# Two-layer kernel on eight cores: the last pair's output quarters and block product in another form

## The chip, the cores and the metric

One Trainium2 chip, all 8 cores, one program on each of them with its own 1024 tokens. The metric is the device time of the slowest core in microseconds.

## What is computed

The input is 8192 tokens with 4096 features. Two layers follow one another, each on a layer-normed input and with a residual:

```
x = x + layernorm(x) @ (W1 * block_mask).T
x = x + layernorm(x) @ W2.T + b + lora(layernorm(x))
```

The mask has blocks of 32 x 32. `lora` routes each token to 2 of 8 experts of rank 16, scales and adds their outputs. The reference works in float32.

## The kernel before

Each core keeps its tokens transposed: features lie on the 128 partitions (32 tiles), tokens along the free axis. X holds the input, X1 the output of the first layer, both bf16. Weight tiles, one per 128 output features, come from HBM into four slots of W. The norm is not applied ahead of a product. The product is taken of the raw rows, and its result is mended: with r the token's inverse deviation (rbc) and m the negated mean (nbc), an output is (product + m * colsum) * r + bias + residual. The column sums come out of the products themselves, from columns of ones beside the tokens (cs1, cs2 at L775).

Most of both layers is multiplied with a Strassen-like scheme. Output tiles p and p + 16 make a pair (HT = 16 pairs). Output features, input features and tokens are each split in two, which gives 2 x 2 blocks, and seven block products in place of eight. The four output quarters of a pair are called c11, c22, c12 and c21: c11 is tile p with tokens 512 to 1023 (H1), c12 the same tile with tokens 0 to 511 (H2), c21 tile p + 16 with H1, c22 tile p + 16 with H2. The sums of blocks of X1 that the products need are held in T1 to T4 (L126 to L129), those of weights are made for each pair by VectorE (`weight_sums` L572, `weight_sum4` L587).

The second layer is the loop over p in each engine's program, in the order written by hand; the engines meet at semaphores only.

- TensorE (L1047 to L1139): product 1 into two banks, product 2 into banks 2 and 3, u2 and u3 added onto product 1's banks, product 5 and then c12's rest into bank c, and last c21's rest onto the two banks of `acc_a(p)` (L1130, L1131). It is 16 times `duo_data` (L933), two matmuls of 256 columns with the same weights, one for each token half and bank, and one more `duo_data` for the lora term (L1139); then sP4. For p = 15 the banks are 4 and 5.
- ScalarE (L409 to L446) copies product 1, u2, product 5 and u3 from PSUM when each is done.
- VectorE (L773 to L811): `own` makes each operation wait for the one before. For c22, c12 and c21 it adds the parts, then does nbc * cs + value (L796, L802, L808), times rbc (L766), plus bias plus X1 (L767, both in `finish`), and counts sY.
- SP (L278 to L290) waits for sY and issues the store of the quarter: c11 L280, c22 L283, c12 L285, c21 L287, 256 KB each. At the end it waits for all stores. Pairs of even and odd p have buffers of their own (L143 to L148); u2 is one buffer.
- POOL (L340 to L350) issues the weight loads, the last one of them some 50 us before the end.

Of the kernel before, what the change touches and what calls it, by code (L numbers as in the profile page):

```python
# [14 lines left out]
NT = 32  # L15
# [8 lines left out]
DB = D + 128  # L24
H1, H2 = slice(TH, T), slice(0, TH)
RT = TH + 8
EC = TH // 2 + 2
NXM = 12
PW = 4
NW = 2 * PW  # L30
# [4 lines left out]
def build_core_program():  # L35
# [10 lines left out]
    with ExitStack() as ctx:  # L46
# [211 lines left out]
        def halves(ap):  # L258
            return ap.rearrange("p (b c) -> p b c", b=2)

        def data(ap):
            return halves(ap)[:, :, 0:TH // 2]
# [11 lines left out]
        def prog_sync(y):  # L274
            y.dma_start(cst[:, 0:292], cst_in[:, 0:292]).then_inc(sCst, 16)
            y.wait_ge(sMq, 5)
            y.dma_start(cst[:, 292:580], cst_in[:, 292:580]).then_inc(sWr, 16)
            for p in range(HT):  # L278
                y.wait_ge(sY, 4 * p + 1)
                y.dma_start(yt_out[p][:, H1].rearrange("p (b c) -> p b c", b=2),  # L280
                            data(c11[p % 2])).then_inc(sSt[0][p % 2], 16)
                y.wait_ge(sY, 4 * p + 2)
                y.dma_start(yt_out[p + HT][:, H2], c22[p % 2]).then_inc(sSt[1][p % 2], 16)  # L283
                y.wait_ge(sY, 4 * p + 3)
                y.dma_start(yt_out[p][:, H2], c12[p % 2]).then_inc(sSt[2][p % 2], 16)  # L285
                y.wait_ge(sY, 4 * p + 4)
                y.dma_start(yt_out[p + HT][:, H1], c21[p % 2]).then_inc(sSt[3][p % 2], 16)  # L287
            for q in range(4):
                for par in range(2):
                    y.wait_ge(sSt[q][par], 16 * (HT // 2))  # L290

        def prog_pool(g):
            def load_mask(n):
# [154 lines left out]
        def prog_vector(v):  # L448
# [324 lines left out]
            for p in range(HT):  # L773
                q11, q22, q12, q21 = c11[p % 2], c22[p % 2], c12[p % 2], c21[p % 2]
                cs1, cs2 = q11[:, 2 * EC - 2:2 * EC - 1], u2[:, 2 * EC - 2:2 * EC - 1]  # L775
                if p == 0:
                    v.wait_ge(sL22, 1)
                else:
                    v.wait_ge(sP2, p + 1)
                v.wait_ge(sP1c, p + 1)  # L780
                v.tensor_tensor(halves(q11), halves(q11), duo(*acc_b), op=ALU.add).then_inc(sBf, 1)
                if p >= 1:
                    weight_sum4(p)
                v.wait_ge(sBf, p + 1)
                own(v.scalar_tensor_tensor(data(q11), halves(nbc[:, H1]), cs1, data(q11), op0=ALU.mult, op1=ALU.add))
                finish(data(q11), p, H1, halves)
                if 1 <= p < HT - 1:
                    weight_sums(p + 1)

                v.wait_ge(sU3c, p + 1)  # L790
                v.wait_ge(sP5c, p + 1)
                own(v.tensor_tensor(q22, q22, q12, op=ALU.add))
                if p == 0:
                    v.tensor_tensor(q22, q22, bank(7), op=ALU.add).then_inc(sLf, 1)
                    v.wait_ge(sLf, 1)
                own(v.scalar_tensor_tensor(q22, nbc[:, H2], cs2, q22, op0=ALU.mult, op1=ALU.add))  # L796
                finish(q22, p + HT, H2, flat)

                v.wait_ge(sP3, p + 1)
                v.tensor_tensor(halves(q12), data(u2), halves(bank(acc_c(p))), op=ALU.add).then_inc(sCf, 1)  # L800
                v.wait_ge(sCf, p + 1)
                own(v.scalar_tensor_tensor(q12, nbc[:, H2], cs1, q12, op0=ALU.mult, op1=ALU.add))  # L802
                finish(q12, p, H2, flat)

                v.wait_ge(sP4, p + 1)
                if p >= 2:
                    v.wait_ge(sSt[3][p % 2], 16 * (p // 2))
                v.scalar_tensor_tensor(halves(q21), halves(nbc[:, H1]), cs2, duo(*acc_a(p))[:, :, 0:TH // 2],  # L808
                                       op0=ALU.mult, op1=ALU.add).then_inc(sAf, 1)
                v.wait_ge(sAf, p + 1)  # L810
                finish(q21, p + HT, H1, flat)  # L811

        def prog_tensor(t):
# [233 lines left out]
            for p in range(HT):  # L1047
                i, j = NT + 1 + 2 * p, NT + 2 + 2 * p
                a, c = acc_a(p), acc_c(p)

                def row1(kt):
                    return W[:, i % NWB, 128 * kt:128 * (kt + 1)]

                def row2(kt):
                    return W[:, j % NWB, 128 * kt:128 * (kt + 1)]

                b1, b2 = row1(NT), row2(NT)

                t.wait_ge(sW[i % NWB], w_landed(i))
                if p == 0:  # L1060
                    t.wait_ge(mAf, HT - PW)
                elif p == 1:
                    t.wait_ge(sHw, 1)
                else:
                    t.wait_ge(sAf, p - 1)
                for kt in range(HT):
                    ins = duo_mm(a, row1(kt), X1[:, kt, TH:], kt == 0, False)
                ins.then_inc(sP1, 1)

                if p == 0:  # L1070
                    flip(1)
                    t.wait_ge(sAc, 1)
                else:
                    t.wait_ge(sBf, p)
                for kt in range(HT):
                    ins = duo_mm(acc_b, row1(HT + kt), X1[:, HT + kt, TH:], kt == 0, False)
                    if p == 0 and kt == 11:
                        broadcast(1, 0)
                if p >= 1:
                    ins = duo_data(acc_b, b1, hw[:, H1], False, True)  # L1080
                ins.then_inc(sP2, 1)

                t.wait_ge(sP1c, p + 1)
                t.wait_ge(sWs, 2 * p + 1)
                if p == 0:
                    t.wait_ge(sT2, 1)
                for kt in range(HT):
                    ins = duo_mm(a, S2[:, 128 * kt:128 * (kt + 1)], T2[:, kt], False, False)
                    if p == 0 and kt == 8:
                        broadcast(1, 1)  # L1090
                ins.then_inc(sU2, 1)

                if p == 0:
                    t.wait_ge(sCa, 8)
                elif p == 1:
                    t.wait_ge(sLf, 1)
                else:
                    t.wait_ge(sCf, p - 1)
                for kt in range(HT):
                    ins = one_mm(c, S1[:, 128 * kt:128 * (kt + 1)], T1[:, kt], kt == 0, False)  # L1100
                ins.then_inc(sP5, 1)

                t.wait_ge(sU2c, p + 1)
                t.wait_ge(sWs, 2 * p + 2)
                if p == 0:
                    t.wait_ge(sT3, 1)
                for kt in range(HT):
                    ins = duo_data(a, row2(kt), T3[:, kt], False, False)
                if p >= 1:
                    ins = duo_data(a, b2, hw[:, H2], False, False)  # L1110
                ins.then_inc(sU3, 1)

                t.wait_ge(sP5c, p + 1)
                t.wait_ge(sW4, p + 1)
                for kt in range(HT):
                    ins = one_mm(c, row1(HT + kt), X1[:, HT + kt, H2], False, False)
                    if p == 0 and kt == 12:
                        t.wait_ge(sCx, 1)
                        for tt in range(8):
                            ins = t.matmul(bank(4 + tt // 4)[:, 128 * (tt % 4):128 * (tt % 4 + 1)],  # L1120
                                           cexp[:, 128 * tt:128 * (tt + 1)], idb[:],
                                           start=(tt % 4 == 0), stop=(tt % 4 == 3), skip_group_check=True)
                        ins.then_inc(sCm, 1)
                if p >= 1:
                    one_mm(c, b1, hw[:, H2], False, True).then_inc(sP3, 1)

                t.wait_ge(sU3c, p + 1)
                if p == 0:
                    t.wait_ge(sT4, 1)
                for kt in range(HT):  # L1130
                    duo_data(a, row2(HT + kt), T4[:, kt], False, False)  # L1131
                if p == 0:
                    t.wait_ge(sHw, 1)
                    duo_data(acc_b, b1, hw[:, H1], False, True)
                    one_mm(c, b1, hw[:, H2], False, True).then_inc(sP3, 1)
                    one_mm(7, b2, hw[:, H2], True, True).then_inc(sL22, 1)
                    duo_data(a, b2, hw[:, H1], False, True).then_inc(sP4, 1)
                else:
                    duo_data(a, b2, hwd, False, True).then_inc(sP4, 1)  # L1139
# [89 lines left out]
```

## Time and profile before

| | us |
|---|---|
| runs shown: median of 3 (lowest to highest) | 954.91 (953.52 to 955.24) |
| the profiled execution | 957.95 |
| its span on the slowest core, core 2 | 956.4 |
| spans of the eight cores | 951.5 to 956.4 |
| PE, DVE, ACT, POOL busy | 895.6, 650.1, 141.0, 83.9 |

The profile is that of the slowest core, in us from its first instruction. PE is TensorE, PEld its weight loads, DVE VectorE, ACT ScalarE, SP SyncE, SPq the issuing of its DMAs. A row of a timeline begins with the start and the duration. L numbers are lines of the kernel. "out<-in" names tensors: pbanks is PSUM, fb and XE hold the output quarters of even and odd pairs (and fb u2), cst the bias, and the name X is also shown for X1 and MK for the lora operand. Matmuls are pipelined and their ends are modelled: the starts are what counts. Idle time of VectorE stands in square brackets with what ended it.

### The profile page before, as it was taken

How to read it: one execution, taken by the hardware profiler on the slowest of the kernel's cores; microseconds unless marked ns; L12 is line 12 of the kernel's file. 1: busy time of each engine (PE TensorE's matmuls, PEld its weight loads, DVE VectorE, ACT ScalarE, POOL GpSimd, SP SyncE). 2: the span in 40 equal slices, each digit the busy share in tenths (PEclk: the TensorE clock that was granted, in tenths of full speed). 3: DMA queues.
4: the chain of work that ended last, by engine and by line, in shares of the span. 5: the costliest groups of instructions: out<-in, count | busy, mean ns of one | idle time of the engine just before them, and what ended most of it. 6: DMA issues, size and time to landing. Idle time of an engine off the chain costs nothing.

```text
span 956.4 us, 16859 instructions; the slowest of 8 cores (951.5 to 956.4 us)
## 1 busy us (share of the span) xinstructions
PE 895.6 (94%) x6714; PEld 630.0 (66%) x6714; DVE 650.1 (68%) x874; ACT 141.0 (15%) x192; POOL 83.9 (9%) x123
## 2 busy tenths in 40 slices
PE   0659799989999999999999999999999999999997
PEld 0215566667766666677766777777777777777775
DVE  4012688888888888988873898655656566665564
ACT  0643000011101111111011220111111010100110
POOL 5200111001101100011000000000000000000000
PEclk9979999999999999999999999999999999999999
DMA  9999999999999999999955728677787777777741
GB/s 133 166 166 154 170 170 169 164 165 146 151 150 154 150 159 157 159 159 156 148 89 69 104 27 158 127 126 131 135 136 136 133 127 117 128 122 125 129 102 45
DMA packets 42973, 129.31 MB, mean 135 GB/s; under 512 B 2960, under 2 KB 7312, under 8 KB 42896
## 3 DMA queue, kind: packets, MB, share of 16 engines
q0 software_dynamic: 31344, 111.16, 78.9%
q1 hardware_dynamic: 11552, 17.08, 5.2%
q8 instruction: 54, 0.88, 0.4%
q14 instruction: 23, 0.19, 0.1%
HBM read 222.60 MB, written 16.78 MB: 250 GB/s over the span
## 4 chain that ended last, share of the span: by engine, by line
PE 72%; DVE 11%; DMA 7%; issue 5%; another core or an unknown queue 5%; DVEq 0%; POOL 0%; POOLq 0%
PE pbanks L939 21%; PE pbanks L930 14%; PE pbanks L929 14%; PE pbanks L934 8%; PE pbanks L935 8%; PE pbanks L819 7%; DMA W<-w_in 7%; DVE MK L460 2%; DVE fb L648 1%; DVE W L602 1%; DVE MK L461 1%; PE pbanks L839 1%; DVE W L491 1%; DVE MK L462 1%
## 5 line engine op out<-in xcount | busy, mean ns | idle before, releaser
L929 PE MATMUL pbanks<-X,W 128*128 128x258 bf16 x1096 | 245.0, 271 | 4.1 <-DVE fb L704 3.4
L930 PE MATMUL pbanks<-X,W 128*128 128x258 bf16 x1096 | 245.1, 274 | 0.0
L939 PE MATMUL pbanks<-X,W 128*128 128x512 bf16 x748 | 168.9, 379 | 0.0
L819 PE MATMUL pbanks<-X,W 128*128 128x344 bf16 x864 | 137.9, 318 | 23.6 <-DMA X<-xt_in 20.1
L934 PE MATMUL pbanks<-X,W 128*128 128x256 bf16 x648 | 144.6, 273 | 0.0
L935 PE MATMUL pbanks<-X,W 128*128 128x256 bf16 x648 | 144.5, 273 | 0.0
L819 PEld LDWEIGHTS pbanks<-X,W 128*128 128x128 bf16 x864 | 84.5, 100 | 72.7 <-issue 30.6
L939 PEld LDWEIGHTS pbanks<-X,W 128*128 128x128 bf16 x748 | 72.1, 98 | 78.9
L929 PEld LDWEIGHTS pbanks<-X,W 128*128 128x128 bf16 x1096 | 107.4, 98 | 20.2 <-issue 5.4
L930 PEld LDWEIGHTS pbanks<-X,W 128*128 128x128 bf16 x1096 | 104.9, 96 | 16.0
L460 DVE TENSOR_TENSOR MK<-MK 128x2048 bf16<-128x2048 bf16 x32 | 39.0, 1219 | 57.1 <-DMA MK<-mk_in 57.1
L934 PEld LDWEIGHTS pbanks<-X,W 128*128 128x128 bf16 x648 | 63.4, 98 | 17.0 <-issue 5.1
L581 DVE TENSOR_TENSOR MK<-W 128x2048 bf16<-128x2048 bf16 x16 | 19.6, 1225 | 79.0 <-DMA W<-w_in 79.0
L935 PEld LDWEIGHTS pbanks<-X,W 128*128 128x128 bf16 x648 | 63.4, 98 | 11.9
L382 ACT ACTIVATE fb<-X 128x1024 bf16<-128x1024 bf16 x32 | 33.7, 1054 | 247.9 <-DVE X L649 162.3
L939 PE MATMUL pbanks<-X,MK 128*128 128x512 bf16 x256 | 57.8, 379 | 0.0
L930 PE MATMUL pbanks<-X,MK 128*128 128x258 bf16 x256 | 57.7, 274 | 0.0
L929 PE MATMUL pbanks<-X,MK 128*128 128x258 bf16 x256 | 57.7, 271 | 0.0
L350 POOL DMA_DIRECT2D W<-w_in x32 | 22.9, 714 | 384.8 <-PE pbanks L939 294.0
L602 DVE TENSOR_TENSOR W<-W,mb 128x4096 bf16<-128x4096 bf16 x22 | 50.4, 2292 | 3.8 <-DVE mb L596 3.8
L296 POOL DMA_DIRECT2D MK<-mk_in x32 | 23.0, 720 | 323.1 <-DVE ms L466 319.7
L939 PEld LDWEIGHTS pbanks<-X,MK 128*128 128x128 bf16 x256 | 25.0, 98 | 26.9
(183 smaller groups left out, 1013.5 us busy)
## 6 DMA issues: line engine op xcount, KB each, us to landing
W<-w_in POOLq DMA_DIRECT2D x32, 1056.0 KB, 12.4
MK<-mk_in POOLq DMA_DIRECT2D x32, 1024.0 KB, 13.7
W<-w_in POOLq DMA_DIRECT2D x30, 1024.0 KB, 17.6
yt_out<-fb SPq DMA_DIRECT2D x40, 256.0 KB, 9.4
X<-xt_in POOLq DMA_DIRECT2D x16, 512.0 KB, 39.0
yt_out<-XE SPq DMA_DIRECT2D x24, 256.0 KB, 12.3
W<-w_in POOLq DMA_DIRECT2D x8, 256.0 KB, 52.7
W<-a_in POOLq DMA_DIRECT2D x1, 1024.0 KB, 10.6
```

Of the source, the lines that this page charges most:

```text
L296: g.dma_start(MK[:, n % 2, :], mk_in[tile_of(n)], max_dma_last_dim=8192).then_inc(sM[n % 2], 16)
L350: g.dma_start(W[:, i % NWB, :], w2_in[j // 2 + HT * (j % 2)], max_dma_last_dim=8448).then_inc(sW[i % NWB], 16)
L382: a.activation(sq[:, n % 2, :], X1[:, tile_of(n), 0:T], AF.Square).then_inc(sQ1, 1)
L460: own(v.tensor_tensor(m[:, 0:2048], m[:, 0:2048], m[:, 2048:4096], op=ALU.add))
L581: own(v.tensor_tensor(S1, a21, a22, op=ALU.add))
L602: v.tensor_tensor(w4, w4, mb[:, n % 2, :].rearrange("p (k j) -> p k j", j=4).unsqueeze(2) .broadcast_to([128, NT, 32, 4]), op=ALU.mult).th ...
L819: ins = t.matmul(piece(slot, c), lhs(i, kt), src[:, kt, PC * c:PC * (c + 1)], start=start, stop=stop, skip_group_check=True)
L929: t.matmul(bank(acc[0])[:, 0:EC], lw, row[:, 0:EC], start=start, stop=stop, skip_group_check=True)
L930: return t.matmul(bank(acc[1])[:, 0:EC], lw, row[:, TH // 2:TH // 2 + EC], start=start, stop=stop, skip_group_check=True)
L934: t.matmul(bank(acc[0])[:, 0:TH // 2], lw, row[:, 0:TH // 2], start=start, stop=stop, skip_group_check=True)
L935: return t.matmul(bank(acc[1])[:, 0:TH // 2], lw, row[:, TH // 2:TH], start=start, stop=stop, skip_group_check=True)
L939: return t.matmul(bank(acc), lw, row, start=start, stop=stop, skip_group_check=True)
```

## The change

For the last pair (p = 15) alone VectorE works out c12's, c22's and c21's terms m * colsum * r + bias + residual into buffers (`known`): for c12 and c22 in the buffers of pair 14, whose stores it waits for, for c21 in its own. When the products are there it multiplies them by r and adds these. TensorE runs the last block product first for the one half of the 512 tokens and then for the other, and counts sP4 after each; VectorE finishes and SP stores c21 in the same halves.

```diff
--- before.py
+++ after.py
@@ -24,7 +24,8 @@
 DB = D + 128
 H1, H2 = slice(TH, T), slice(0, TH)
 RT = TH + 8
-EC = TH // 2 + 2
+EH = TH // 2
+EC = EH + 2
 NXM = 12
 PW = 4
 NW = 2 * PW
@@ -284,10 +285,15 @@
                 y.wait_ge(sY, 4 * p + 3)
                 y.dma_start(yt_out[p][:, H2], c12[p % 2]).then_inc(sSt[2][p % 2], 16)
                 y.wait_ge(sY, 4 * p + 4)
-                y.dma_start(yt_out[p + HT][:, H1], c21[p % 2]).then_inc(sSt[3][p % 2], 16)
+                if p < HT - 1:
+                    y.dma_start(yt_out[p + HT][:, H1], c21[p % 2]).then_inc(sSt[3][p % 2], 16)
+            for h in range(2):
+                y.wait_ge(sY, 4 * HT + h)
+                y.dma_start(yt_out[NT - 1][:, TH + EH * h:TH + EH * (h + 1)],
+                            c21[1][:, EH * h:EH * (h + 1)]).then_inc(sSt[3][1], 16)
             for q in range(4):
                 for par in range(2):
-                    y.wait_ge(sSt[q][par], 16 * (HT // 2))
+                    y.wait_ge(sSt[q][par], 16 * (HT // 2 + (1 if q == 3 and par == 1 else 0)))
 
         def prog_pool(g):
             def load_mask(n):
@@ -787,6 +793,40 @@
                 if 1 <= p < HT - 1:
                     weight_sums(p + 1)
 
+                if p == HT - 1:
+                    def known(ap, cs, n, cols):
+                        own(v.scalar_tensor_tensor(ap, nbc[:, cols], cs, rbc[:, cols], op0=ALU.mult, op1=ALU.mult))
+                        own(v.scalar_tensor_tensor(ap, ap, bias[:, n:n + 1], X1[:, n, cols], op0=ALU.add, op1=ALU.add))
+
+                    known12, known22 = c12[0], c22[0]
+                    v.wait_ge(sSt[2][0], 16 * (HT // 2))
+                    known(known12, cs1, p, H2)
+                    v.wait_ge(sU2c, HT)
+                    v.wait_ge(sSt[1][0], 16 * (HT // 2))
+                    known(known22, cs2, p + HT, H2)
+                    v.wait_ge(sSt[3][1], 16 * (p // 2))
+                    known(q21, cs2, p + HT, H1)
+
+                    v.wait_ge(sU3c, HT)
+                    v.wait_ge(sP5c, HT)
+                    own(v.tensor_tensor(q22, q22, q12, op=ALU.add))
+                    own(v.tensor_tensor(q22, q22, rbc[:, H2], op=ALU.mult))
+                    v.tensor_tensor(q22, q22, known22, op=ALU.add).then_inc(sY, 1)
+
+                    v.wait_ge(sP3, HT)
+                    v.tensor_tensor(halves(q12), data(u2), halves(bank(acc_c(p))), op=ALU.add).then_inc(sCf, 1)
+                    v.wait_ge(sCf, HT)
+                    own(v.tensor_tensor(q12, q12, rbc[:, H2], op=ALU.mult))
+                    v.tensor_tensor(q12, q12, known12, op=ALU.add).then_inc(sY, 1)
+
+                    for h in range(2):
+                        v.wait_ge(sP4, HT + h)
+                        cols = slice(EH * h, EH * (h + 1))
+                        own(v.tensor_tensor(u2[:, cols], bank(acc_a(p)[h])[:, 0:EH],
+                                            rbc[:, TH + EH * h:TH + EH * (h + 1)], op=ALU.mult))
+                        v.tensor_tensor(q21[:, cols], q21[:, cols], u2[:, cols], op=ALU.add).then_inc(sY, 1)
+                    break
+
                 v.wait_ge(sU3c, p + 1)
                 v.wait_ge(sP5c, p + 1)
                 own(v.tensor_tensor(q22, q22, q12, op=ALU.add))
@@ -1127,6 +1167,14 @@
                 t.wait_ge(sU3c, p + 1)
                 if p == 0:
                     t.wait_ge(sT4, 1)
+                if p == HT - 1:
+                    for h in range(2):
+                        for kt in range(HT):
+                            t.matmul(bank(a[h])[:, 0:EH], row2(HT + kt), T4[:, kt, EH * h:EH * (h + 1)],
+                                     start=False, stop=False, skip_group_check=True)
+                        t.matmul(bank(a[h])[:, 0:EH], b2, hwd[:, EH * h:EH * (h + 1)],
+                                 start=False, stop=True, skip_group_check=True).then_inc(sP4, 1)
+                    break
                 for kt in range(HT):
                     duo_data(a, row2(HT + kt), T4[:, kt], False, False)
                 if p == 0:
```

## Rows read from the trace of the kernel before

**Rows 1.** The page: busy time, span share and count of TensorE's matmuls; chain by engine.

```profile
PE 895.6 (94%) x6714; PEld 630.0 (66%) x6714; DVE 650.1 (68%) x874; ACT 141.0 (15%) x192; POOL 83.9 (9%) x123
...
PE 72%; DVE 11%; DMA 7%; issue 5%; another core or an unknown queue 5%; DVEq 0%; POOL 0%; POOLq 0%
```

**Rows 2.** The chain of waits, 950 us to the end: start, duration, what.

```profile
950.93 0.12 PE pbanks L935
...
952.87 0.75 DVE XE L767
```

**Rows 3.** Timeline of TensorE's last products.

```profile
943.50 3.62 PE L939 MATMUL pbanks<-X,W 128*128 128x512 bf16 x16
946.95 0.38 PE L939 MATMUL pbanks<-MK,W 128*128 128x512 bf16 x1
947.17 0.27 PE L934 MATMUL pbanks<-X,W 128*128 128x256 bf16 x1
...
950.77 0.27 PE L935 MATMUL pbanks<-MK,W 128*128 128x256 bf16 x1
```

**Rows 4.** Windows: length, busy of each engine, granted clock, DMA share, GB/s.

```profile
945.00:950.00 5.00, 5.00 (x37) 3.51 (x36) 4.48 (x7) 0.00 (x0) 0.00 (x0) 1.00 0.14 54
```

**Rows 5.** Timeline of VectorE in the last pair.

```profile
936.51 0.75 DVE L767 SCALAR_TENSOR_TENSOR fb<-fb,cst,X 128x512 f32<-128x512 f32 x1
944.58 0.69 DVE L792 TENSOR_TENSOR XE<-XE 128x512 f32<-128x512 f32 x1 [7.32 <-ACT XE L433]
945.38 0.75 DVE L796 SCALAR_TENSOR_TENSOR XE<-nbc,fb,XE 128x512 f32<-128x512 f32 x1
...
947.03 0.75 DVE L767 SCALAR_TENSOR_TENSOR XE<-XE,cst,X 128x512 f32<-128x512 f32 x1
947.70 0.68 DVE L800 TENSOR_TENSOR XE<-fb,pbanks 128x512 f32<-128x512 f32 x1
...
950.14 0.75 DVE L767 SCALAR_TENSOR_TENSOR XE<-XE,cst,X 128x512 f32<-128x512 f32 x1
951.22 0.75 DVE L808 SCALAR_TENSOR_TENSOR XE<-nbc,fb,pbanks 128x512 f32<-128x512 f32 x1 [0.33 <-PE pbanks L935]
952.07 0.69 DVE L766 TENSOR_TENSOR XE<-XE,rbc 128x512 f32<-128x512 f32 x1
952.87 0.75 DVE L767 SCALAR_TENSOR_TENSOR XE<-XE,cst,X 128x512 f32<-128x512 f32 x1
```

**Rows 6.** Timeline of ScalarE: the copies of u2 and u3.

```profile
936.70 0.60 ACT L421 ACTIVATE fb<-pbanks 128x516 f32<-128x516 f32 x1 [6.72 <-PE pbanks L930]
...
943.81 0.60 ACT L433 ACTIVATE XE<-pbanks 128x512 f32<-128x512 f32 x1 [3.12 <-PE pbanks L935]
```

**Rows 7.** Timeline of SP: stores of pair 14 (two) and of pair 15.

```profile
924.47 0.33 SPq L283 DMA_DIRECT2D yt_out<-fb  x1
927.57 0.33 SPq L285 DMA_DIRECT2D yt_out<-fb  x1
...
950.96 0.33 SPq L285 DMA_DIRECT2D yt_out<-XE  x1
953.69 0.33 SPq L287 DMA_DIRECT2D yt_out<-XE  x1
```

**Rows 8.** DMA view from 953.5 to 957 us: 40 slices of 0.0875 us; the issue.

```profile
GB/s 0 0 0 0 0 0 0 0 0 0 0 164 328 374 374 398 374 374 398 188 24 0 0 0 0 0 0 0 0 0 0 0 0 0 0 0 0 0 0 0
...
yt_out<-XE SPq DMA_DIRECT2D x1, 256.0 KB, 2.4
```

**Rows 9.** Groups by form, VectorE: count, busy us, mean ns of one, idle before.

```profile
L531 DVE TENSOR_TENSOR fb<-fb,rbc 128x1024 f32<-128x1024 f32 x8 | 9.8, 1223 | 0.5
...
L463 DVE TENSOR_TENSOR MK<-MK 128x256 bf16<-128x256 bf16 x32 | 9.3, 292 | 3.3
```

**Rows 10.** DMA views from 904.5 to 906 us (c21, pair 13) and 0 to 3 us.

```profile
yt_out<-XE SPq DMA_DIRECT2D x1, 256.0 KB, 12.9
...
cst<-cst_in SPq DMA_DIRECT2D x1, 146.0 KB, 2.4
```

## The prediction

> **What bounds the kernel now.** I read the page first. TensorE is busy for 94% of the span and the chain that ended last lies on it for 72%, VectorE for 11% [rows 1]. As many weight loads as matmuls are counted, 6714 each: every matmul already has its own load [rows 1]. The change touches only the last pair of the second layer, so the average says little and I went on to the end of the chain of waits: its last pieces are the final matmul of TensorE at 950.93 and then VectorE's operations up to the one at 952.87 [rows 2]. Then TensorE's timeline of the last products [rows 3], the windows [rows 4], VectorE's and ScalarE's timelines [rows 5, 6], SP's issues [rows 7] and the DMA view of the last store [rows 8].
>
> What is to be seen: until 950 TensorE has no gap (5.00 us busy of 5.00, granted clock 1.00 of 2.4 GHz [rows 4]). Its last product, 34 matmuls of 256 columns, starts at 947.17, and its last matmul at 950.77: (950.77 - 947.17) / 33 = 0.109 us apiece [rows 3]. 0.45 us after that last start VectorE begins, at 951.22. Three operations over 512 tokens follow, at 951.22, 952.07 and 952.87, and end at 953.62: 2.40 us [rows 5]. SP issues the last store at 953.69 [rows 7], its data moves for some 0.85 us (from slice 11 to slice 20, of 0.0875 us each), it lands 2.4 us after the issue, at 956.1 [rows 8], and the span ends at 956.4. So behind the last matmul's start come 0.45 + 2.40 + 0.07 + 2.4 + 0.3 = 5.6 us in which no product runs. This tail is what the change can shorten; the 950 us ahead of it stay.
>
> **The change, part by part.**
>
> 1. *Six operations added ahead of the tail.* The terms without products of three output quarters are made by two scalar_tensor_tensor each, each waiting for the one before. VectorE's last operation of quarter c11 starts at 936.51, and the next one only at 944.58, after 7.32 us idle, released by ScalarE's copy of 943.81 [rows 5, 6]. A scalar_tensor_tensor of this size takes 0.75 us, and with the own wait the next starts 0.75 + 0.10 = 0.85 later (952.07 - 951.22) [rows 5]. Six run from about 937.2 to 937.2 + 6 x 0.85 = 942.3: hidden by the idle time, 2.3 us to spare. Without that cover they would cost 5.1 us. Their waits: the copy of u2 (936.70, 0.60 long [rows 6]) is there before the third. The stores of pair 14 whose buffers serve as scratch were issued at 924.47 and 927.57 [rows 7]; stores in this stretch, with no weight load left, land in 2.4 us like the last one [rows 8], so by 930. The slow one I found took 12.9 us, beside a weight load [rows 10], and would be there by 940.5: see the rivals. The store of pair 13 that wrote from c21 is that slow one, issued by 906, landed by 919.
>
> 2. *Quarter c22.* Before, four operations from 944.58, the last starting at 947.03 and ending at 947.78 [rows 5]. Now three tensor_tensor: the step from one to the next is 0.80 (944.58 to 945.38), so 944.58, 945.38, 946.18, end 946.87 (0.69 each). Its store is issued 0.9 us earlier; nobody waits for that at the end.
>
> 3. *Quarter c12.* Its first operation started at 947.70, behind c22, with the product done. The matmul it needs starts at 946.95 with 512 columns [rows 3]; by the 0.45 us behind a matmul of 256 columns and another 0.11 for the longer one it is ready at 947.51. So now 947.51, 948.31, 949.11, end 949.80, where before the last of four started at 950.14 and ended at 950.89 [rows 5].
>
> 4. *The last product in two halves.* The same 34 matmuls of 256 columns, the same number of loads. Before, two neighbours shared weights but loaded them twice all the same [rows 1], so I cost the order at nothing. The first half's last matmul starts at 947.17 + 16 x 0.109 = 948.91 and is there at 949.36; VectorE is free at 949.8 and does the half's two operations until 950.75. The second is there at 951.22, as before. New is that 17 neighbours in a row add onto the same columns of one bank, 0.109 us apart. The shortest such distance that I found is that of the 512-column matmuls, (946.95 - 943.50) / 16 = 0.216 us, without a stall [rows 3]. Bounds for the cost: nothing, and 34 x (0.27 - 0.109) = 5.5 us if each waited until its predecessor's modelled end (a 256-column matmul is shown as 0.27 us long). I take nothing, since the results of a matmul follow each other at the spacing of its columns; no reason is seen for a gain.
>
> 5. *Two half-size operations in place of three whole ones.* No f32 tensor_tensor with 256 elements is in the trace. 512 take 0.69 us and 1024 take 1.22 [rows 5, 9], a line of 0.53 per 512, so 256 give 0.69 - 0.27 = 0.43. The bounds are 0.29 (256 elements of bf16 [rows 9]) and 0.69 (no saving by size). I take the 0.43: it is the line through the two rows of the same type. From 951.22: 0.43 + 0.10 + 0.43 = 0.96, end 952.18, against 2.40: **1.44 us saved** (bounds 0.92 to 1.72).
>
> 6. *The last store at half size.* SP is free: the first half's store is issued at about 950.8 and takes 0.33 to issue [rows 7], and its data are gone before those of the second begin. The last one moves 128 rows of 1 KB in place of 2 KB. Half of the 0.85 us of data is 0.42. From below, a load of 146 KB, rows just over 1 KB, landed in 2.4 us like the 256 KB store [rows 10], that is nothing saved. I take **0.40 us**, nearer to the store's own data stretch, since the load also has to read HBM first.
>
> A rule here: the Trainium skill, DMA: Bandwidth & Descriptors, section Anatomy of one DMA, gives a DMA a fixed part of about 2.0 us and adds bytes / 436 GB/s. An estimate by this page of the Trainium skill would save 0.30 in place of 0.40, and the sum would be 1.74 in place of 1.84; for the 256 KB store it gives 2.6 us where [rows 8] show 2.4.
>
> Another speaks against halving. Two operations of 256 elements take 0.86 us by the line above where one of 512 takes 0.69: 0.17 more per cut [rows 5, 9]. It costs nothing here, since the first half runs before 951.22. The Trainium skill, VectorE: DVE Perf Modes, section The TRN2 errata, has the same as a rule: every instruction pays a fixed latency, so tiles of at least 512 elements are advised.
>
> The sum: 1.44 + 0.40 = 1.84 us. The profiled execution took 957.95 us with a span of 956.4, so 956.1 after. The median of the runs shown, 954.91, is 3.0 us lower (the range there is 953.52 to 955.24), and I carry the same difference over: 954.91 - 1.84 = **953.1**. About 0.2% (1.9 us) is what a measurement of this kernel can tell from no change, and the sum lies just under it.
>
> **The rivals.**
>
> *The small store is no faster* (the landing is all latency): 1.44 saved, 953.5. For it: the 146 KB load; against it: the 0.85 us in which data visibly move.
>
> *The halving gives nothing, only the terms worked out beforehand do.* VectorE would come too late to the first half, or a half-size operation would cost 0.69: 0.69 + 0.10 + 0.69 = 1.48 against 2.40, saving 0.92, so 954.0. Against it: 0.5 us of slack ahead of 951.22 and the line of [rows 9]. The scratch wait would make it late too: were pair 14's c12 store as slow as 12.9 us, the six operations would run from 940.5 to 945.6, c22's chain would end at 947.9, c12's at 950.2 and the first half at 951.1, just ahead of 951.22; a store slower than that begins to cost.
>
> *The change doesn't shorten what ends last*, as when another core's end or the host of waits behind the stores sets it: 954.9. Against it: the end of the slowest core's chain is just these operations [rows 2].
>
> *Slower: the neighbouring matmuls onto one bank stall.* Place: the last product. It decides from 1.84 / 34 = 0.054 us per matmul, and is slower by over 0.2% from (1.84 + 1.9) / 34 = 0.11, a spacing of 0.22. At the modelled length of 0.27 it costs 5.5 us: 954.9 + 5.5 - 1.84 = 958.6. For it: no row shows a distance under 0.216 onto the same columns. Against it: the 512-column stream runs at full rate though its matmuls too are shown longer (0.38) than their distance of 0.216 [rows 3], so a matmul starts on the same bank before its predecessor has ended.
>
> **How the numbers follow.** Forecast 0.78; store no faster 0.10; halving without effect 0.05; no effect at all 0.03; stall 0.04. The forecast's 1.84 against a bound of 1.9, with runs that scatter over 1.7 us, comes out as faster by over 0.2% about every second time (0.41), the rest within 0.2%; the slower store adds 0.03 to faster. Slower is the stall and 0.01 of scatter. That gives 0.44, 0.51 and 0.05. The range: from 1.84 + 0.3 (operations at 0.29) plus 1.1 of scatter of a median, 951.6, to a saving of 0.92 with 0.6 of scatter, 954.6; stall and the edges are left out.
>
> **What would show it.** Right: VectorE's six new operations between 937 and 942.5, the next one still released by ScalarE's copy; the last product's spacing 0.109; the first half's operations done before the last matmul; from the last matmul's start to VectorE's end 0.45 + 0.96 us in place of 2.85; half operations of 0.43; the last store landing in about 2.0 us. Wrong: a spacing over 0.11 in the last product, VectorE without idle time before the second half, half operations near 0.69, a landing of 2.4, or a store of the scratch buffers that VectorE waits for.

## The result, and the profile after

The changed kernel took 952.32 us, the median of 19 runs, and the kernel before 954.14 in as many on the same chips; the ratio is 0.998 (95% interval 0.9973 to 0.9987). The ratio leaves out the executions in which the cores of one die ran longer at a lower granted clock, four of the 19 for the changed kernel. A ratio of 0.998 is 1.9 us less, with 1.2 to 2.6 in the interval. The forecast was 1.84 us less and a time of 953.1, in a range from 951.6 to 954.6, with about even chances for falling inside or outside of 0.2%. The measured ratio lies on that bound. The forecast time started from a median of 954.91 of three executions; that kernel's median over 19 is 954.14, and this difference of 0.77 us is nearly all that separates 953.1 from 952.32.

TensorE's last products in the changed kernel (timeline; core 6, the slowest, span 949.7 us) answer to [rows 3]:

```profile
942.27 0.38 PE L979 MATMUL pbanks<-MK,W 128*128 128x512 bf16 x1
942.48 1.91 PE L1173 MATMUL pbanks<-X,W 128*128 128x256 bf16 x16
944.23 0.27 PE L1175 MATMUL pbanks<-MK,W 128*128 128x256 bf16 x1
944.34 1.91 PE L1173 MATMUL pbanks<-X,W 128*128 128x256 bf16 x16
946.09 0.27 PE L1175 MATMUL pbanks<-MK,W 128*128 128x256 bf16 x1
```

From 942.48 to 944.34 stand 17 matmuls of the first half: 1.86 / 17 = 0.109 us each, the spacing that the alternating order had. From the first to the last start the product takes 3.61 us, before 3.60. Adding 17 times in a row onto the same columns costs nothing.

VectorE's timeline of the same stretch answers to [rows 5]:

```profile
932.50 0.74 DVE L798 SCALAR_TENSOR_TENSOR fb<-nbc,fb,rbc 128x512 f32<-128x512 f32 x1
933.72 0.75 DVE L799 SCALAR_TENSOR_TENSOR fb<-fb,cst,X 128x512 f32<-128x512 f32 x1 [0.47 <-DVE fb L798]
934.72 0.75 DVE L798 SCALAR_TENSOR_TENSOR fb<-nbc,fb,rbc 128x512 f32<-128x512 f32 x1 [0.24 <-DVE fb L799]
...
937.35 0.75 DVE L799 SCALAR_TENSOR_TENSOR XE<-XE,cst,X 128x512 f32<-128x512 f32 x1
939.90 0.69 DVE L812 TENSOR_TENSOR XE<-XE 128x512 f32<-128x512 f32 x1 [1.79 <-ACT XE L439]
...
942.75 0.69 DVE L817 TENSOR_TENSOR XE<-fb,pbanks 128x512 f32<-128x512 f32 x1 [0.57 <-PE pbanks L979]
...
944.34 0.69 DVE L820 TENSOR_TENSOR XE<-XE,fb 128x512 f32<-128x512 f32 x1
944.95 0.42 DVE L825 TENSOR_TENSOR fb<-pbanks,rbc 128x256 f32<-128x256 f32 x1
945.47 0.43 DVE L827 TENSOR_TENSOR XE<-XE,fb 128x256 f32<-128x256 f32 x1
946.47 0.42 DVE L825 TENSOR_TENSOR fb<-pbanks,rbc 128x256 f32<-128x256 f32 x1 [0.57 <-PE pbanks L1175]
947.00 0.43 DVE L827 TENSOR_TENSOR XE<-XE,fb 128x256 f32<-128x256 f32 x1
```

The six new operations end at 938.10, and 1.79 us of idle time remain before the next, which ScalarE still releases. The first half is finished at 945.90, ahead of the last matmul. For the second VectorE waits 0.57 us, then works for 0.96 us where three operations took 2.40.

The last store, DMA view from 947.4 us to the end (40 slices of 0.0575 us), answers to [rows 8]:

```profile
GB/s 0 0 0 0 0 0 0 0 0 0 0 0 0 0 0 0 160 374 303 321 410 338 232 125 18 0 0 0 0 0 0 0 0 0 0 0 0 0 0 0
...
yt_out<-XE SPq DMA_DIRECT2D x1, 128.0 KB, 1.9
```

Its data move for 9 slices, 0.52 us, and it lands after 1.9 us in place of 2.4.

A change of 0.2% is small against the scatter of the runs, so the experiments are read by three stretches of the end of the span, each the mean over the eight cores of one profiled execution: the **tail** from the start of the last matmul to the end of the span, its first part up to the end of VectorE's last operation, and the **rest** behind that (the issue of the store, its landing, the closing waits). The closing waits are those of SP for the stores. The last column is the time from the start of the last product to the end of the span, which also takes in what TensorE does more or less. They are differences of rows of each core's timeline; the spread over the cores is in brackets.

```
kernel          tail                  to VectorE's end   rest                  last product to end
before          5.39 (5.20 to 5.69)   2.85               2.54 (2.35 to 2.84)   8.99
changed         3.53 (3.38 to 3.68)   1.33               2.20 (2.05 to 2.35)   7.13
 again          3.46 (3.37 to 3.67)   1.34               2.12                  7.06
 third          3.42 (3.37 to 3.53)   1.33               2.09                  7.02
 fourth         3.50 (3.38 to 3.80)   1.34               2.17                  7.11
known_only      4.34 (4.29 to 4.36)   1.86               2.47 (2.43 to 2.50)   7.94
halves_only     5.29 (5.16 to 5.52)   3.13               2.16 (2.03 to 2.39)   8.89
one_store       3.80 (3.70 to 4.06)   1.33               2.46 (2.36 to 2.73)   7.40
late_known      4.60 (4.52 to 4.75)   2.45               2.15 (2.08 to 2.30)   8.20
pieces          2.96 (2.92 to 2.99)   1.01               1.95 (1.91 to 1.98)   6.75
thin            3.18 (3.04 to 3.43)   1.23               1.95 (1.81 to 2.20)   6.90
fold            2.94 (2.85 to 3.07)   0.80               2.14 (2.05 to 2.27)   6.76
fold_pieces     2.58 (2.52 to 2.75)   0.62               1.96 (1.90 to 2.13)   6.49
```

VectorE's part is the same on all cores within 0.02 us; the spread is the store's. From before to the mean of the four profiles of the changed kernel the tail falls from 5.39 to 3.48: 1.91 us, beside 1.9 us by the ratio above. Ahead of the last product the variants don't differ in any order: over the cores it starts on average at 942.2, 942.2, 942.7 and 942.7 us in known_only, halves_only, one_store and the changed kernel, profiled on one chip, though their tails go from 5.29 to 3.46.

### The profile page after: what moved, and what is told of

It reads as the page before. It is cut to its first block, busy times and chain, and to the rows that moved or that the text cites. A ratio compares the mean times of both kernels' runs of the same rounds, so it can differ in the third digit from the quotient of the medians.

```text
span 949.7 us, 16817 instructions; the slowest of 8 cores (946.7 to 949.7 us)
## 1 busy us (share of the span) xinstructions
PE 889.5 (94%) x6656; PEld 628.9 (66%) x6714; DVE 652.5 (69%) x879; ACT 141.0 (15%) x192; POOL 83.9 (9%) x123
## 4 chain that ended last, share of the span: by engine, by line
PE 72%; DVE 11%; DMA 6%; issue 5%; another core or an unknown queue 4%; DVEq 0%; POOL 0%; POOLq 0%
PE pbanks L979 21%; PE pbanks L970 14%; PE pbanks L969 14%; PE pbanks L974 8%; PE pbanks L975 7%; PE pbanks L859 7%; DMA W<-w_in 6%; DVE MK L466 2%; DVE fb L654 1%; DVE W L608 1%; DVE MK L467 1%; PE pbanks L879 1%; DVE W L497 1%; DVE MK L468 1%
## 5 line engine op out<-in xcount | busy, mean ns | idle before, releaser
L979 PE MATMUL pbanks<-X,W 128*128 128x512 bf16 x720 | 164.0, 379 | 1.5
L859 PE MATMUL pbanks<-X,W 128*128 128x344 bf16 x864 | 135.4, 315 | 20.2 <-DMA X<-xt_in 17.4
L974 PE MATMUL pbanks<-X,W 128*128 128x256 bf16 x632 | 141.1, 273 | 0.0
L975 PE MATMUL pbanks<-X,W 128*128 128x256 bf16 x632 | 141.0, 273 | 0.0
L979 PE MATMUL pbanks<-X,MK 128*128 128x512 bf16 x240 | 54.4, 379 | 0.9
L787 DVE TENSOR_TENSOR fb<-fb,pbanks 128x516 f32<-128x516 f32 x16 | 11.1, 692 | 50.7 <-PE pbanks L975 50.7
```

The lines of the kernel that those rows point to most:

```text
L859: ins = t.matmul(piece(slot, c), lhs(i, kt), src[:, kt, PC * c:PC * (c + 1)], start=start, stop=stop, skip_group_check=True)
L974: t.matmul(bank(acc[0])[:, 0:TH // 2], lw, row[:, 0:TH // 2], start=start, stop=stop, skip_group_check=True)
L975: return t.matmul(bank(acc[1])[:, 0:TH // 2], lw, row[:, TH // 2:TH], start=start, stop=stop, skip_group_check=True)
L979: return t.matmul(bank(acc), lw, row, start=start, stop=stop, skip_group_check=True)
```

## Experiments

**1. The changed kernel again** (three times, once with each group of experiments and on the same chip as that group).

> The changed kernel itself on this chip, for comparison: tail 3.6 us, two operations of 0.43 us on each half, ratio to before 0.998.

> The changed kernel once more, on the chip of these three: tail 3.6 us, ratio to before 0.998.

> The changed kernel once more, on the chip of these two: tail 3.5 us, ratio to before 0.998.

In order the ratios are 0.9974 (0.9963 to 0.9985), 0.9975 (0.9964 to 0.9985) and 0.998 (0.9971 to 0.9989): 1.9 to 2.5 us. The tails are those of the table.

**2. The terms worked out beforehand, alone.** The last product runs in the old order with one semaphore, and c21 is finished and stored whole (here VectorE's part of the edit):

```diff
-                    for h in range(2):
-                        v.wait_ge(sP4, HT + h)
...
+                    v.wait_ge(sP4, HT)
+                    own(v.tensor_tensor(halves(u2[:, 0:TH]), duo(*acc_a(p))[:, :, 0:EH], halves(rbc[:, H1]), op=ALU.mult))
+                    v.tensor_tensor(q21, q21, u2[:, 0:TH], op=ALU.add).then_inc(sY, 1)
```

> The change with the last product and the last store left whole: only the terms worked out beforehand remain. Measured by the tail: from the start of the last matmul to the end of the span it was 956.4 - 950.77 = 5.6 us before and 949.7 - 946.09 = 3.6 us in the changed kernel. My theory: three operations (2.40 us) become two whole ones, 0.69 + 0.10 + 0.69 = 1.48, and the store lands as before; tail 4.7 us, some 0.9 us less than before, ratio to before about 0.999. Rival, that the halves carry the gain and the terms only make room for them: tail 5.6.

Ratio 0.9985 (0.9976 to 0.9994), tail 4.34 us, 1.05 less than before. VectorE's timeline (core 5):

```profile
947.56 0.69 DVE L821 TENSOR_TENSOR fb<-pbanks,rbc 128x512 f32<-128x512 f32 x1 [1.43 <-PE pbanks L970]
948.35 0.69 DVE L822 TENSOR_TENSOR XE<-XE,fb 128x512 f32<-128x512 f32 x1
```

Two whole operations take 1.48 us as expected. The expected 4.7 was taken from core 2's tail of 5.6; from the mean of 5.39 my theory gives 4.4 to 4.5. The part up to VectorE's end is 1.86, that is 1.48 and 0.38: the first operation starts 0.38 us behind the last matmul's start where it was 0.45. In the chain of waits of the kernel before, two waits of VectorE (DVEq) stand between them:

```profile
951.06 0.03 issue
951.09 0.02 DVEq L805
951.11 0.05 issue
951.15 0.02 DVEq L807
951.17 0.04 issue
951.22 0.76 DVE XE L808
```

The second one (for the store two pairs back, long there) costs 0.02 + 0.05 = 0.07 us behind the first. In known_only a single wait stands there, and from the end of the matmul in the chain to VectorE's start are 0.10 us (947.46 to 947.56) where here are 0.16 (951.06 to 951.22). In the changed kernel it stands ahead of c21's known terms, in idle time.

**3. The halves alone.** The kernel before with the last product, c21's operations and its store in halves:

```diff
+                    for h in range(2):
+                        v.wait_ge(sP4, HT + h)
...
+                        own(v.scalar_tensor_tensor(q21[:, cols], nbc[:, tok], cs2, bank(acc_a(p)[h])[:, 0:EH],
+                                                   op0=ALU.mult, op1=ALU.add))
+                        finish(q21[:, cols], p + HT, tok, flat)
```

> The kernel before with only the last product and the last store in halves; every half gets the three operations that the whole had. My theory: VectorE comes from quarter c12 only about at the start of the last matmul, so the first half's three operations (about 0.48 + 0.43 + 0.48 and two gaps of 0.10, 1.6 us) push the second half's behind them; VectorE ends some 3.1 us after the last matmul's start, where it was 2.85, and only the smaller store (0.5 us) is won: tail 5.4 us, no measurable change of the time. Rival, that halving pays by itself: the second half begins 0.4 us behind the last matmul's start, tail 4.3 us.

Ratio 1.0006 (0.9996 to 1.0015), tail 5.29. VectorE's timeline (core 5; the last matmul starts at 947.78):

```profile
947.15 0.75 DVE L773 SCALAR_TENSOR_TENSOR XE<-XE,cst,X 128x512 f32<-128x512 f32 x1
947.82 0.47 DVE L817 SCALAR_TENSOR_TENSOR XE<-nbc,fb,pbanks 128x256 f32<-128x256 f32 x1
948.39 0.43 DVE L772 TENSOR_TENSOR XE<-XE,rbc 128x256 f32<-128x256 f32 x1
948.92 0.48 DVE L773 SCALAR_TENSOR_TENSOR XE<-XE,cst,X 128x256 f32<-128x256 f32 x1
949.33 0.47 DVE L817 SCALAR_TENSOR_TENSOR XE<-nbc,fb,pbanks 128x256 f32<-128x256 f32 x1
949.90 0.42 DVE L772 TENSOR_TENSOR XE<-XE,rbc 128x256 f32<-128x256 f32 x1
950.43 0.48 DVE L773 SCALAR_TENSOR_TENSOR XE<-XE,cst,X 128x256 f32<-128x256 f32 x1
```

No operation waits: the first half's product has long been done when c12 is finished, and both halves run behind c12, six operations where there were three. VectorE ends 0.28 us later than before, and the smaller store just outweighs it. This is the reading of the whole change: of the 1.91 us the terms alone bring 1.05, the halves alone 0.10 (0.38 from the smaller store, less the 0.28), and the other 0.76 come only from both together. By the timelines it is the shorter chains of c22 and c12 that let the first half run under the last product; experiment 5 tests it.

**4. One store in place of two.**

```diff
-            for h in range(2):
-                y.wait_ge(sY, 4 * HT + h)
...
+            y.wait_ge(sY, 4 * HT + 1)
+            y.dma_start(yt_out[NT - 1][:, H1], c21[1]).then_inc(sSt[3][1], 16)
```

> The changed kernel, but c21 of the last pair is stored in one piece of 256 KB after both halves. My theory, that landing depends on size: it lands 2.4 us after its issue in place of 1.9, tail 4.1 us. Rival, that landing is latency alone: 1.9 to 2.0 us, tail 3.6.

Ratio 0.9987 (0.9977 to 0.9996), tail 3.80 us. The expectation named a single core's numbers; by the means, a last store of 256 KB leaves a rest of 2.54, 2.47 and 2.46 us (before, known_only, one_store), one of 128 KB 2.20, 2.12, 2.09 and 2.17. The size is worth 2.49 - 2.15 = 0.34 us: less than the 0.5 that the expectation put on it, and the rival of latency alone falls. With 64 KB (experiment 6) the rest is 1.95, with 32 KB (experiment 7) also 1.95.

**5. c21's known terms made late**, behind quarter c12 (the three lines with `known(q21, cs2, p + HT, H1)` and its wait moved down to just ahead of the loop over the halves).

> The changed kernel, with c21's two operations for the known terms moved behind quarter c12, out of the idle time of VectorE. My theory: the first half has only about 0.5 us of slack, and 1.7 us of work go in ahead of it; both halves then run without idle time and VectorE ends about 2.6 us after the last matmul's start in place of 1.3: tail 4.9 us. Rival, that there is room enough wherever the terms are made: tail 3.6.

Ratio 0.9989 (0.9979 to 0.9999), tail 4.60. VectorE's timeline (core 4; the last matmul starts at 945.66):

```profile
944.53 0.74 DVE L798 SCALAR_TENSOR_TENSOR XE<-nbc,fb,rbc 128x512 f32<-128x512 f32 x1
945.37 0.75 DVE L799 SCALAR_TENSOR_TENSOR XE<-XE,cst,X 128x512 f32<-128x512 f32 x1
946.30 0.42 DVE L825 TENSOR_TENSOR fb<-pbanks,rbc 128x256 f32<-128x256 f32 x1 [0.17 <-DVE XE L799]
946.83 0.42 DVE L827 TENSOR_TENSOR XE<-XE,fb 128x256 f32<-128x256 f32 x1
947.17 0.41 DVE L825 TENSOR_TENSOR fb<-pbanks,rbc 128x256 f32<-128x256 f32 x1
947.69 0.43 DVE L827 TENSOR_TENSOR XE<-XE,fb 128x256 f32<-128x256 f32 x1
```

The two operations bring 1.7 us of work and cost 1.12 on VectorE's end: the slack of 0.57 us takes up the rest. The 0.17 us ahead of the first half is again an added wait: 0.10 us lie between two operations with one wait and 0.07 more come with the second. The place of c21's known terms, not only their being separate, carries over half of the gain.

**6. Three pieces.** The product, its operations and stores in pieces of 128, 256 and 128 tokens, of the banks 5, 4 and 5; the third waits until VectorE has read the first:

```diff
+PIECES = [(1, 0, EQ), (0, 0, EH), (1, EQ, EH)]
...
+                    for h, (b, lo, hi) in enumerate(PIECES):
+                        if h == 2:
+                            t.wait_ge(sPr, 1)
```

> The changed kernel with the last product in three pieces of 128, 256 and 128 tokens, each with its own matmuls, operations and store. My theory: VectorE's last part falls to 0.29 + 0.10 + 0.29 = 0.68 us and the store lands about 0.1 earlier, but 34 matmuls of 128 columns are held to their weight loads of 0.10 us in place of 0.055 by columns: the last product takes 1.5 us longer; the tail is 3.2 us, the whole 1.1 us slower than the changed kernel. Rival, that 128 columns take half of 256: the last product as long as before (3.7 us), the whole 0.4 us faster.

Ratio 0.9978 (0.9969 to 0.9987), beside 0.9975 of the changed kernel on the same chip: not told apart. From the last product's start to the end 6.75 us against 7.02, so 0.27 of the rival's 0.4. My theory of the weight loads fell. TensorE's timeline (core 4):

```profile
944.32 1.06 PE L1179 MATMUL pbanks<-X,W 128*128 128x128 bf16 x16
945.21 0.22 PE L1181 MATMUL pbanks<-MK,W 128*128 128x128 bf16 x1
945.27 1.91 PE L1179 MATMUL pbanks<-X,W 128*128 128x256 bf16 x16
947.01 0.27 PE L1181 MATMUL pbanks<-MK,W 128*128 128x256 bf16 x1
947.22 1.05 PE L1179 MATMUL pbanks<-X,W 128*128 128x128 bf16 x16
948.11 0.22 PE L1181 MATMUL pbanks<-MK,W 128*128 128x128 bf16 x1
```

Matmuls of 128 columns follow each other at (945.21 - 944.32) / 16 = 0.056 us, half of 0.109, with a new weight tile for each. Each load is shown 0.10 us long, so the loads overlap each other as well as the matmuls. What TensorE loses is one step: from 947.01 to 947.22 are 0.21 us where the spacing is 0.109. There it waits for VectorE's read of the first piece, which ends at 947.07 in VectorE's timeline. That is 0.06 us behind the start of the second piece's last matmul; in the kernels of experiments 7 and 9 (cores 6 and 3) it is 0.33 and 0.11 ahead of it, and the step is 0.11 us: there a wait that is already met costs TensorE nothing.

**7. A thin last piece**, the same kernel cut at 192, 256 and 64 tokens (`EQ = EH * 3 // 4`).

> The kernel with three pieces, cut at 192, 256 and 64 tokens in place of 128, 256 and 128. In the run with pieces 128 columns cost 0.056 us a matmul, half of 256, though a weight load is shown as 0.10 us. My theory now: loads follow each other at half their shown length or so, and are the limit below 128 columns: the 17 matmuls of 64 columns stay at about 0.05 us in place of 0.028, 0.4 us lost, and VectorE still works on the piece of 256 when the last one is done, so that nothing is won by its two operations of about 0.22: from the start of the last product to the end of the span no less than in the run with pieces (6.8 us). Rival: matmuls of 64 columns at 0.028 us and the end 0.2 us earlier.

Ratio 0.9971 (0.9959 to 0.9983), not told apart from the changed kernel's 0.998 beside it. Last product to end 6.90, no less than 6.75, as expected, but not by the reason of the loads. Timelines of TensorE and VectorE (core 6):

```profile
946.43 0.63 PE L1179 MATMUL pbanks<-X,W 128*128 128x64 bf16 x16
946.89 0.19 PE L1181 MATMUL pbanks<-MK,W 128*128 128x64 bf16 x1
```

```profile
947.23 0.43 DVE L831 TENSOR_TENSOR XE<-XE,fb 128x256 f32<-128x256 f32 x1
947.57 0.22 DVE L828 TENSOR_TENSOR fb<-pbanks,rbc 128x64 f32<-128x64 f32 x1
947.89 0.23 DVE L831 TENSOR_TENSOR XE<-XE,fb 128x64 f32<-128x64 f32 x1
```

64 columns take (946.89 - 946.43) / 16 = 0.029 us: here the rival was right. VectorE is the limit: it finishes the piece of 256 only 0.77 us after the last matmul's start, and the thin piece comes behind it.

**8. The known terms added by TensorE.** c21's terms are divided by the inverse deviation, rounded to bf16 and added by one matmul with the identity per half; one multiplication is left. In the cut below q21 holds the reciprocal of the inverse deviation, made ahead of the pair. The rounding of these terms to bf16 is a change of the computation:

```diff
+                    own(v.scalar_tensor_tensor(q21, X1[:, p + HT, H1], bias[:, p + HT:p + HT + 1], q21,
+                                               op0=ALU.add, op1=ALU.mult))
+                    v.scalar_tensor_tensor(kb, nbc[:, H1], cs2, q21, op0=ALU.mult, op1=ALU.add).then_inc(sKb, 1)
...
+                        t.matmul(bank(a[h])[:, 0:EH], idb[:], kb[:, EH * h:EH * (h + 1)],
+                                 start=False, stop=False, skip_group_check=True)
```

> The changed kernel, with c21's known terms divided by the inverse deviation, rounded to bf16 and added into PSUM by one more matmul per half (identity as weights), so that one multiplication is left on each half. The reciprocal goes into VectorE's idle time ahead of the last pair. My theory: VectorE's last part is 0.43 in place of 0.96 us, TensorE does 2 x 0.109 us more: tail 3.1 us, net 0.3 us less than the changed kernel, too little for the timing to show. Rival, that the extra operations run out of cover ahead of c22 or that the matmul waits for the terms: the last product starts late and the whole is slower than the changed kernel.

Ratio 0.9973 (0.9963 to 0.9983). The tail is 2.94, the part to VectorE's end 0.80 (0.38 and 0.42), and last product to end 6.76, 0.26 us less than the changed kernel's 7.02 on that chip. The size expected is seen in the trace and not in the timing.

**9. Both variants together.**

> The two variants together: c21's known terms added by TensorE and three pieces of 128, 256 and 128 tokens with one multiplication each. My theory: from the last matmul's start 0.32 us to VectorE's 0.29, and a store of 64 KB: tail about 2.6 us; TensorE does 0.22 us more and gives back none of it; from the start of the last product to the end of the span 6.4 us in place of 6.7 to 6.8 with one of the two and 7.2 in the changed kernel. The whole time some 0.7 us under the changed kernel, at the edge of what the timing shows. Rival: the last product waits for VectorE's read of the first piece and gains nothing.

Ratio 0.9975 (0.9966 to 0.9985), with 0.998 for the changed kernel beside it. Last product to end 6.49 us, 0.6 less than 7.11, near the 6.4 expected, and VectorE's timeline (core 3) has idle time ahead of the second and the third piece again; the first follows c12 directly:

```profile
948.02 0.28 DVE L833 TENSOR_TENSOR XE<-pbanks,rbc 128x128 f32<-128x128 f32 x1
948.79 0.42 DVE L833 TENSOR_TENSOR XE<-pbanks,rbc 128x256 f32<-128x256 f32 x1 [0.49 <-PE pbanks L1187]
949.80 0.29 DVE L833 TENSOR_TENSOR XE<-pbanks,rbc 128x128 f32<-128x128 f32 x1 [0.58 <-PE pbanks L1187]
```

It has the shortest end in the profiles. That it is faster than the changed kernel the runs don't show: the intervals overlap for the greater part.

## Why the prediction came out as it did

- *Parts 1 to 3, the hidden operations and the shorter chains.* The mechanism was right; the size of the six operations was off. I had the six operations in 5.1 us with 2.3 to spare. They took from 932.50 to 938.10, 5.60 us, and left 1.79: the steps that I put at 0.85 had waits of 0.47, 0.24 and 0.17 us at three places. At the second three waits stand in a row and at the third two, which at 0.07 us for each added wait gives the 0.24 and 0.17 beside the usual 0.10. What lengthens the first is open: only one wait stands there, and in the kernels of experiments 8 and 9 the same two operations follow each other at 0.85 us. It cost nothing here. The slack ahead of the second half, put at 0.5, was 0.57.
- *Part 4, the order of the product.* Costed at nothing, and it cost nothing: 3.60 us before and after. The slower rival, a stall on one bank, is ruled out, at 128 and 64 columns too.
- *Part 5, the half-size operations.* 0.42 and 0.43 us against 0.43 from the line through two rows; 1.44 us saved, as summed.
- *Part 6, the store.* 0.40 us in the sum. From the kernel before to the four profiles of the changed one the rest falls by 0.39 (2.54 to 2.15); by the means of all three kernels that end with a store of 256 KB it is 0.34. With a rest of 2.35 to 2.84 over the cores of the kernel before the two are not told apart, so the term was right or up to 0.06 too large. The Trainium skill, DMA: Bandwidth & Descriptors, section Anatomy of one DMA, with its bytes / 436 GB/s, gave 0.30, an estimate from a fit that the section makes for DMAs issued through gpsimd, where SP issues this store; the measured values lie above it.
- *Not in the sum:* the second wait ahead of c21's first operation, which the change moves into idle time, worth 0.07 us. The prediction took the 0.45 us behind the last matmul as given; it became 0.38, and for the same reason c12 began 0.48 us behind its last matmul (942.75 - 942.27), not 0.56. VectorE's part of the tail fell by 1.52 (1.44 and this wait), the rest by 0.39, together 1.91, against a sum of 1.84. If the store is worth only 0.34, the closeness is in part luck: a term left out and one too large nearly cancel.
- *The rivals.* That the halving gives nothing is true of the halving alone (experiment 3) and not beside the known terms: without it 0.86 us of the 1.91 would be missing (experiment 2). That the smaller store is no faster is ruled out by experiment 4, that nothing ends sooner by the tails.
- *The range.* Added up from its terms its low end is 951.7, not 951.6; the measured time lies inside either way.
- The rule against small tiles that the prediction weighed stands with its price, and with its limit. For each operation that is cut in two VectorE works about 0.16 us longer (twice 0.42 or 0.43 against 0.69): by the timelines above 64, 128, 256 and 512 elements take 0.22, 0.29, 0.42 and 0.69 us. It was free while idle time lay ahead of the last piece and decided in experiments 3 and 7, where there was none.

## What to carry to other kernels

Behind the last matmul only the operations that truly need it should remain: terms that need no product go into idle time ahead, and the last product is ordered so that a part is finished under it. In these runs cutting paid where the engine behind had idle time before the last piece, and hardly where it had none; so shorten its chain first, then cut, and look at that idle time after every cut. A gain as small as the scatter of the runs is best read from the stretch that it changes, on all cores.

## What was not expected of the hardware

- Weight loads did not hold back the narrow matmuls here. Each is shown 0.10 us long, yet matmuls with a new tile each followed at 0.056 us with 128 columns and 0.029 with 64 (the granted clock is 1.00 of 2.4 GHz there). The Trainium skill, TensorE: Matmul & The Clock Gate, section Back-to-back issue gap, has N / 2.4 + 2.5 ns for a matmul by itself, which agrees (56 and 29), and about 81 ns for a sustained stream of loads and matmuls with N = 128, which these 17 in a row do not show; they stay at 56.
- A wait whose semaphore is long there still costs on VectorE's path, 0.07 us behind another wait (0.10, 0.17 and 0.24 us between two operations with one, two and three waits); between two matmuls of TensorE it costs nothing that the starts show.
- A last store of 256, 128, 64 and 32 KB leaves 2.49, 2.15, 1.95 and 1.95 us behind VectorE's end: from 64 to 32 KB nothing more was won. Only one kernel ends with 32 KB, and in it a store of 128 KB that became ready 0.46 us earlier goes ahead of it, so a store of 32 KB by itself is not shown.
